# Waits on TensorE's progress between pairs of GpSimd's indirect sends, in a linear-attention and mixture-of-experts layer

**Profiler page.** One profiled execution on the slowest core, in us unless ns is written; L12 is line 12 of the kernel. 1 busy time (PEld: TensorE's weight loads), 2 busy tenths in 40 slices (PEclk: granted clock), 3 DMA queues, 4 the chain that ended last, 5 costly groups with the idle time before them and its releaser, 6 DMA issues. The chain is left out here.

```text
span 538.4 us, 7473 instructions
## 1 busy us (share of the span) xinstructions
PE 338.5 (63%) x2233; PEld 295.0 (55%) x2233; DVE 272.1 (51%) x1009; ACT 163.3 (30%) x365; POOL 208.3 (39%) x227
## 2 busy tenths in 40 slices
PE   4686777829529529349157151699999999885000
PEld 4474556618418418247146120699899889785000
DVE  8448237617505506418235231268676757653291
ACT  3623225204114114124011011255545555432000
POOL 2001720560640640732714727136555555445100
PEclk9978757955955957858756567799999999999555
DMA  7899800010110000100000000433133312111699
GB/s 194 285 414 419 340 28 1 34 55 1 34 35 1 33 33 0 36 16 5 25 7 6 12 3 8 132 91 106 35 113 108 108 39 90 31 39 36 242 394 315
DMA packets 35170, 52.55 MB, mean 98 GB/s; under 512 B 4807, under 2 KB 27431, under 8 KB 33089
## 3 DMA queue, kind: packets, MB, share of 16 engines
q1 hardware_dynamic: 28480, 41.43, 21.7%
q0 software_dynamic: 6656, 10.72, 6.2%
HBM read 22.95 MB, written 33.16 MB: 104 GB/s over the span
## 5 line engine op out<-in xcount | busy, mean ns | idle before, releaser
L441 POOL DMA_INDIRECT places<-xs,spot x128 | 125.1, 978 | 210.5 <-issue 210.5
L457 POOL DMA_INDIRECT shares<-yo,row_tokens x80 | 79.9, 999 | 81.4 <-issue 60.5
L1162 DVE SCALAR_TENSOR_TENSOR hid_lo<-bank,hid_hi 128x512 fp32r<-128x512 f32 x80 | 53.0, 687 | 22.5 <-issue 12.9
L859 ACT ACTIVATE hid_hi<-bank 128x512 fp32r<-128x512 f32 x80 | 46.3, 605 | 26.9 <-PE bank L668 14.2
L668 PE MATMUL bank<-rt_hi,w_hi 128*128 128x256 f32 x160 | 48.5, 303 | 3.2 <-DVE rt_lo L1144 2.5
L668 PE MATMUL bank<-hid_hi,w_hi 128*128 128x256 f32 x160 | 48.3, 302 | 1.5 <-DVE yo L1181 1.5
L668 PE MATMUL bank<-rt_lo,w_hi 128*128 128x256 f32 x160 | 45.2, 283 | 0.0
L668 PE MATMUL bank<-rt_hi,w_lo 128*128 128x256 f32 x160 | 45.2, 282 | 0.0
L668 PE MATMUL bank<-hid_hi,w_lo 128*128 128x256 f32 x160 | 45.1, 282 | 0.0
L668 PE MATMUL bank<-hid_lo,w_hi 128*128 128x256 f32 x160 | 45.1, 282 | 0.0
L514 PE MATMUL bank<-ident,g_sb 128*128 128x128 f32 x8 | 3.3, 418 | 63.5 <-issue 36.8
(11 more groups left out here) (143 smaller groups left out, 754.3 us busy)
## 6 DMA issues: line engine op xcount, KB each, us to landing
shares<-zeros SPq DMA_DIRECT2D x8, 1024.0 KB
pair<-shares SPq DMA_DIRECT2D x8, 1024.0 KB, 11.6
places<-empty SPq DMA_DIRECT2D x8, 720.0 KB, 9.3
rows<-places SPq DMA_DIRECT2D x8, 576.0 KB
xs<-in_L_attn_x_dram SPq DMA_DIRECT2D x8, 512.0 KB, 4.9
out_dram<-xs SPq DMA_DIRECT2D x8, 512.0 KB, 6.1
w<-L_ffn_experts_inter_dram SPq DMA_DIRECT2D x8, 256.0 KB, 8.8
w<-n_L_ffn_experts_out_dram SPq DMA_DIRECT2D x8, 256.0 KB
```

The source lines that it names most:

```text
L441: g.indirect_dma_start(out=places, out_offset=bass.IndirectOffsetOnAxis(ap=spot[:, b.n, k, t:t + 1], axis=0), in_=xs[:, b.n, t, :], in_off ...
L457: g.indirect_dma_start(out=shares, out_offset=bass.IndirectOffsetOnAxis(ap=row_tokens[:, e.u, t:t + 1], axis=0), in_=yo[:, e.u, t, :], in_ ...
L859: f(hid_hl[0][:, v, 2 * h:2 * h + 2, :].rearrange("p i n -> p (i n)"), bank[2 + 2 * v + h][:], ACT.Relu).then_inc(h_hi_ready, 1)
L1162: v.scalar_tensor_tensor(out=lo, in0=bank[2 + 2 * w + h][:], scalar=0.0, in1=hi.bitcast(F32), op0=ALU.max, op1=ALU.subtract).then_inc(h_lo ...
```

**Timings so far.**

| | us |
|---|---|
| median of 3 runs | 536.74 (536.04 to 537.78) |
| the profiled execution | 540.11, of which span 538.4 |
| first half, up to GpSimd's last send | 339.5 |
| GpSimd's send of one sequence, 16 DMAs | 20.2 |
| busy: PE, DVE, ACT, POOL | 338.5, 272.1, 163.3, 208.3 |

**Task.**

```
x = x + attention(layernorm(x))       # 16 heads of 8; q, k = elu(.) + 1; no softmax
    kv  = sum over tokens of k v^T;   out = q kv / max(q sum(k), 1e-6);   out @ w_out.T
x = x + experts(layernorm(x))         # 8 experts, 128 -> 512 -> 128, relu between
    weights = softmax(x @ W_router.T + b); the best 2 experts of each token
    each expert takes the first 1280 tokens that chose it; its output is weighted and
    added back to the token's row
```

**Change tried.** GpSimd's `send` gets a wait ahead of the two sends of a tile t. For sequences 1 to 7 `keep_step(n, t)` waits, for tiles 2 to 7, until TensorE has reached a given point in the sequences that follow: the second half of y of sequence n+1 (t = 2), g of sequence n+2 (t = 3), then kv, the first half of o (t = 4, 5), the first turned x of sequence n+3 (t = 6) and the first half of its k (t = 7). At the end of the run, where those sequences do not exist, other semaphores stand in for some of them and the rest fall away; sequence 7 has no waits. For sequence 0 `keep_head(t)` does the same with other values. Tiles 0 and 1 go out as before. No send is added, removed or moved to another queue; no other engine's program changes.

```diff
@@ gpsimd
+            def keep_step(n, t):
+                if t == 2 and n + 2 <= NB:
+                    pool.wait_ge(y_made, (n + 2) * CH)
+                elif t == 3 and n + 3 <= NB:
+                    pool.wait_ge(g_made, n + 3)
+                elif t == 4 and n + 3 <= NB:
+                    pool.wait_ge(kv_made, n + 3)
+                elif t == 4 and n + 2 == NB:
+                    pool.wait_ge(x1_turned[1], NB)
+                elif t == 5 and n + 3 <= NB:
+                    pool.wait_ge(o_made, (n + 2) * CH + 1)
+                elif t == 5 and n + 2 == NB:
+                    pool.wait_ge(logits_made, NB)
+                elif t == 6 and n + 4 <= NB:
+                    pool.wait_ge(x_turned[0], n + 4)
+                elif t == 7 and n + 4 <= NB:
+                    pool.wait_ge(k_made, (n + 3) * CH + 1)
+                elif t == 7 and n + 3 == NB:
+                    pool.wait_ge(o_made, NB * CH)
+                elif t == 7 and n + 2 == NB:
+                    pool.wait_ge(pos_made, NB)
+
+            def keep_head(t):
+                if t == 2:
+                    wait(pool, kv_made, 2)
+                elif t == 3:
+                    wait(pool, o_made, CH + 1)
+                elif t == 4:
+                    wait(pool, x_turned[0], 3)
+                elif t == 5:
+                    wait(pool, o_made, CH + 2)
+                elif t == 6:
+                    wait(pool, y_made, CH + 1)
+                elif t == 7:
+                    wait(pool, y_made, CH + 2)
+
             def send(b):
                 for t in range(TILES):
+                    if b.n == 0:
+                        keep_head(t)
+                    else:
+                        keep_step(b.n, t)
                     for k in range(TOP):
```

**Effect.** New time over old: 0.893, so faster.

The changed kernel takes **480.4 us** in the median of 4 runs (476.5 to 483.7), beside 536.4 for the kernel before: ratio 0.893, 95% interval 0.884 to 0.902. Forecast were 471 us, with 442 to 505. A second series on another chip gave 478.6 beside 539.2, ratio 0.889 (0.882 to 0.896). The ratios of this document go by the fast runs alone (a run more than 1.5% above the fastest of its kernel counts as slow), so they can differ a little from the ratio of the medians. The profiled execution took 483.2 us, with a span of 481.3 against 538.4: 57.1 us less.

What follows compares the result with a forecast made beforehand. No engine is full; late TensorE hand-overs during GpSimd's 16-send bursts bound the kernel. Savings 32.7 + 13.6 + 8 + 7 + 5 - 1 = 65 us from 540.1 give about 475, adjusted to 471 us; range 442 to 505.

Steps and rivals of the forecast that it cites:

- first stretch: Sequence 0's stretch: twelve sends still run together, the run of sends ends sooner; saving 5 us (0 to 8).
- three steps of 37.5: Three full steps, first send to next sequence's first send: each falls to 26.6 us, saving 10.9 each, 32.7 together.
- the step of 40.2: The fourth full step in the first half: falls to 26.6 us, saving 13.6 us.
- the step from 251.6: Step starting at 251.6 us: g copied 11.2 us late, less 3 us for two chains left, saving 8 us.
- the step from 289.1: Step starting at 289.1 us: late logits and idle index searches, together 9 us, less 2 left, saving 7.
- last sends, experts: Run's end: sequence 6's last pair waits for `pos_made` ahead of sequence 7's sixteen sends; 1 us lost.
- What lateness is left: Hand-overs in a changed step: three chains of four to six sends, 1.5 us each (0.3 to 3), 4.5 together.
- floor of 22.1: Full step's chain without late hand-overs: burst start to g's end, then ACT's copy to next burst; 22.1 us.
- The reserve of 2 us of clock: PE's clock of 0.70 within the step's chain: at full clock some 2 us would go; kept out of the sum.
- The chains run together: Rival on GpSimd's waits: milestones already reached, so the store never drains; step near 32 us, 499 us total; chance 0.18.
- Each pair stalls by itself: Rival: any pair of sends holds TensorE's releases 2.6 us; step 42.9 us, total 572 us; chance 0.07.
- The lateness is the recording's: No-change rival: trace records back up behind sends, so unprofiled runs have no lateness to gain; 537 us; chance 0.05.

**Why the prediction was right, and where it was off.**

**The bound and its cause.** That a burst of sends, and no engine's work, makes 16 of the 37.5 us of a step is shown by the run without sends beside it. That the backlog goes by the number of instructions is shown by the 24 tiny matmuls. That the length of the step does not hang on the sends' payload, which the prediction left open, is shown by the empty sends. Each of the three is a single run, with an effect of 16, 3 and 0 us in a step.

**The sum, term by term**, from the two splits by stretch (the places of the first sends):

| term | predicted | measured |
|---|---|---|
| first send earlier (no wait stands ahead of it) | not in the sum | 51.97 - 50.37 = 1.6 |
| first stretch | 5 | 46.9 - 41.9 = 5.0 |
| three steps of 37.5 | 32.7 | 9.0 + 8.5 + 9.9 = 27.4 |
| the step of 40.2 | 13.6 | 12.0 |
| the step from 251.6 | 8 | 7.5 |
| the step from 289.1 | 7 | 3.6 |
| last sends, experts | -1 | 1.1 - 1.2 = -0.1 |
| sum | 65 | 57 |

The step from 251.6 is the least certain row. A second profile of the changed kernel has 26.9 us there, a saving of 10.7, and 28.8, 28.2, 29.0 and 27.0 in the four steps before it:

```profile
205.28:232.14 26.86, 17.24 (x105) 15.31 (x103) 15.18 (x82) 4.44 (x11) 15.57 (x16) 0.69 0.06 18
```

**What lateness is left** is the term that was mis-sized. I charged three chains 1.5 us each, on a floor of 22.1. The changed kernel has two chains of six, which make g 3.3 us late and the positions 4.3 us in the step shown, on a floor of 21.0: 28.3 - 21.0 = 7.3 us against 4.5. The milestone of tile 2, y, was to end a first chain of four, and opened no gap. The row of four in the experts, which gave the price, was the wrong neighbour for six in a row: in it 1.7 us was the most, and six hold two to two and a half times that. In the four steps together this is 32.7 + 13.6 - 27.4 - 12.0 = 6.9 us, most of the 8 us by which the sum was too large.

**The step from 289.1** was off by another 3.4. There tiles 2 and 4 find their milestones reached, tile 3 has none, and ten sends run together from 235.57. The logits come late as they did in the earlier trace rows:

```profile
243.66 1.06 PE L608 MATMUL bank<-wr_t,x1t 128*128 128x8 f32 x8 [0.85 <-issue]
...
249.87 0.23 DVE L1046 TENSOR_TENSOR logit<-bank,ln 128x64 f32<-128x64 f32 x1 [5.91 <-remote]
```

The matmuls end at 244.72 and DVE starts at 249.87, 5.1 us late; only the idle times in its index searches are gone.

**The reserve of 2 us of clock** was real but came only in part: the clock reached 0.76 to 0.88, where without sends it reaches 1.00.

**The rivals.** "The chains run together" was not the whole, but it is what the excess is made of, and shifting the milestones made more of it and not less. "Each pair stalls by itself" would have shown as a late release behind the two pairs of 187.32 and 190.57, and there is none. "The lateness is the recording's" is not settled, though the prediction took it for unlikely. All four runs gained some 56 us as the profiled one did 57; but every run on record lists a span and a granted clock as the profiled one does, so none is known to have run without records. A store that fills by the number of instructions, whatever their size, is also what that rival would look like. The rule of the Trainium skill, page "NOTIFIC — the notification-queue block", section "Overflow: three behaviours, one of which stalls the engine", of records that press back on their producers, would fit such a store; that it is one of records, no run here shows or rules out. The other rule, of the Trainium skill's page "SBUF — State Buffer", section "SBUF: two separate sides", would have stretched sends moved beside DVE's work; 16 sends of a stretch are busy 15.57 to 15.64 us in the changed kernel and 15.57 before, so here the trace shows no such hold; whether DVE ran an instruction in a two-port mode beside them, no run shows.

**Left open:** which of a send's steps on GpSimd holds the releases, and what the store is; whether a run without records has the same lateness. The bend between 1.8 and 3.1 us of pause is measured and not explained.

**What to carry to other kernels.**

When several engines resume together right behind a burst of GpSimd's indirect sends, compare the end of the releasing matmul with the start of the waiting instruction: the wait may be for a release that is held, not for work. Leave time between GpSimd's sends while other engines issue many short instructions, in any division; GpSimd may be busy with something else in it. Here 3.1 us for sixteen sends gave as much as 4.3, and with 4.3 in six or three pieces the sends of one sequence began to run into those of the next. A fixed pause gave that more surely than waits on progress, which let everything through once they are late. Where a profile is all there is, keep in mind that the recording itself may have a part in such a hold. Take the price of such a hold from a row as long as the one that the change leaves.

**What the hardware showed that I had not expected.**

Indirect sends back to back hold TensorE's releases even where they write next to nothing (0.12 MB in place of 10.72, steps of 37.7 us), and 24 matmuls of 0.03 us each ahead of a hand-over made it 16.7 us late. Beside some 130 matmuls in a step one send in 1.28 us gave steps of 37.5 us and one in 1.39 in the mean (22.2 / 16) steps of 34 to 37; one in 1.47 (23.5 / 16) and one in 1.54 (24.7 / 16) gave 25 to 30.
